# A recommendation tower on eight cores: an eleventh one-hot table, shorter last steps, and the third layer in one VectorE instruction

## The chip, the cores and the metric

The kernel runs on all 8 cores of one Trainium2 chip. Each core computes 256 of the 2,048 samples, with no exchange between cores. The metric is the device time of the slowest core in microseconds. Engines are TensorE (PE), VectorE (DVE), ScalarE (ACT), GpSimd (POOL) and SyncE (SP).

## What is computed

For each sample, 27 embedding rows of 128 floats are looked up, one from each of 27 tables (nine of 1,000 rows, nine of 1,250, eight of 12,500 and one of 125,000). All 351 pairwise dot products and 16 context features go through three dense layers (367 to 512 to 256 to 1).

```
e = jnp.stack([tbl_f[ids[:, f]] for f in range(27)], axis=1)
dot = jnp.einsum('bnd,bmd->bnm', e, e)
z = dot[:, iu, ju]                       # upper triangle, 351 pairs
h = jnp.concatenate([z, dense_ctx], axis=1)
h = jnp.maximum(h @ W_top1 + b_top1, 0.0)
h = jnp.maximum(h @ W_top2 + b_top2, 0.0)
y = h @ W_top3
```

(The reference writes out the 27 lookups one by one; everything is fp32.)

## The kernel before

A core's 256 samples are two tiles of 128. An embedding arrives in one of two ways.

*One-hot tables.* The `NO` = 10 smallest tables are loaded whole. For each, the ids are first spread over all partitions by a matmul with a picker (`spread_ids`, line 355). Then a one-hot matrix is made by comparing them with row numbers (VectorE, line 716, some parts on ScalarE, lines 606 and 609). Then TensorE multiplies table and one-hot, 128 rows (a chunk) at a time, for both tiles at once (256 columns, line 377). Tables of equal chunk count are taken in pairs: units 0 to 3 are pairs of 1,000-row tables (8 chunks each), unit 4 is the ninth of those, unit 5 one table of 1,250 rows (10 chunks). Unit 0 is multiplied in fp32. The others are split into a high half, which ScalarE converts (line 616), and a low half, which VectorE subtracts (`make_lo`, line 724), and take two passes of the faster fp32r matmul, high and then low. `DVE_RUNS` lists the chunks that one VectorE instruction compares.

*Gathered tables.* GpSimd issues indirect DMAs of 128 rows each (line 340), with the index from `ids`. Between two of them stands a memset of a spacer (line 335), except ahead of the first six. For each tile one gather fetches a "wide" slot for all 128 samples; the other 16 slots come in steps of samples, 4 gathers to a step of 32 samples. The last steps of tile 1 have 16 samples and 2 gathers each. There are 34 gathers. TensorE transposes what has arrived (line 389, wide slots line 397).

Both kinds are moved out of PSUM (line 556) into `et`, which holds 32 columns for each sample. `RING` is the order of these units, and `BANK_OF` their banks. Then come, for each tile: the gram matmuls, four samples each (line 424), in 8 batches of 16 samples over four banks (`gram_batch`); copies out of PSUM by ScalarE and VectorE (line 566); transposes on VectorE that bring samples onto partitions (lines 732 and 735); copies that pick the pairs (lines 578, 583, 588); a transpose back on TensorE (line 439); layer 1 (line 442), relu (lines 742 and 667), layer 2 with its outputs on partitions (line 481), relu with a bias per partition (line 667, and 742 for one of them), layer 3 as two matmuls with one output row (line 492), a copy (lines 698 and 803) and one store (line 317).

The order on each engine is written out by hand, and semaphores tie the engines together. The gram phase of tile 0 starts when the last one-hot unit has been moved (`gram_ready`):

```
wait_moved(pe, max([("oh", NU - 1), ("tg", k, r)] + WIDES[k], key=RING.index))
```

TensorE begins with matmuls on zeros (line 430), four, then the first spread, then six more. All other spreads for units 1 to 3 follow at once, and then unit 0. SyncE issues the loads of the tables, the weights and the context in one queue.

## Time and profile before

| | |
|---|---|
| Timed runs (3) | median 76.32 us, 75.77 to 76.45 |
| The profiled execution | 75.1 us, its span 73.1 us on the slowest core |
| Spans of the eight cores | 71.6 to 73.1 us |
| PE busy | 63.9 us (87%), 450 matmul records |
| DVE busy | 45.6 us (62%), 62 instructions |
| ACT busy | 44.4 us (61%), 73 instructions |
| POOL busy | 48.7 us (67%), 70 instructions |
| DMA | 4,268 packets, 9.06 MB |

The span runs from the first to the last instruction on a core; the execution's own time is 2.0 us longer. Matmuls are pipelined, so a busy PE is not a PE at its peak, and an fp32 matmul stands in the records as two. Rows of the timeline give the start in microseconds from the span's start, the duration, the engine, the line, the instruction, what it writes and reads, the shapes, how many such rows follow each other, and in brackets how long the engine was idle before and who ended that. PEld is TensorE's weight load, SPq the issue of a DMA by SyncE.

### The profile page before, as it was taken

How to read it: one execution, taken by the hardware profiler on the slowest of the kernel's cores; microseconds unless marked ns; L12 is line 12 of the kernel's file. 1: busy time of each engine (PE TensorE's matmuls, PEld its weight loads, DVE VectorE, ACT ScalarE, POOL GpSimd, SP SyncE). 2: the span in 40 equal slices, each digit the busy share in tenths (PEclk: the TensorE clock that was granted, in tenths of full speed). 3: DMA queues.
4: the chain of work that ended last, by engine and by line, in shares of the span. 5: the costliest groups of instructions: out<-in, count | busy, mean ns of one | idle time of the engine just before them, and what ended most of it. 6: DMA issues, size and time to landing. Idle time of an engine off the chain costs nothing.

```text
span 73.1 us, 1222 instructions; the slowest of 8 cores (71.6 to 73.1 us)
## 1 busy us (share of the span) xinstructions
PE 63.9 (87%) x450; PEld 58.4 (80%) x450; DVE 45.6 (62%) x62; ACT 44.4 (61%) x73; POOL 48.7 (67%) x70
## 2 busy tenths in 40 slices
PE   3999999999999999959989999589299958869980
PEld 3888888887999998949969999479199948749940
DVE  1279999599099999999401645875724190581321
ACT  2930599900949999999362596578705394551420
POOL 6787878897889789788987888888788810000000
PEclk9999999999999999999999999999999999999999
DMA  0759899999999896212011211111122110000000
GB/s 0 173 120 269 278 294 294 307 262 343 318 370 312 249 343 270 74 36 67 5 36 49 58 49 36 40 36 36 36 56 56 45 36 0 0 0 0 0 0 1
DMA packets 4268, 9.06 MB, mean 124 GB/s; under 512 B 1659, under 2 KB 1926, under 8 KB 4262
## 3 DMA queue, kind: packets, MB, share of 16 engines
q1 hardware_dynamic: 3154, 6.74, 28.5%
q0 software_dynamic: 1088, 2.23, 11.8%
q8 instruction: 3, 0.05, 0.3%
q14 instruction: 3, 0.02, 0.1%
q10 hardware_dynamic: 20, 0.01, 0.0%
HBM read 8.98 MB, written 0.00 MB: 123 GB/s over the span
## 4 chain that ended last, share of the span: by engine, by line
POOL 63%; issue 13%; PE 12%; DMA 6%; DVE 2%; ACT 1%; POOLq 0%; DVEq 0%
POOL gath L340 48%; POOL spacer L335 15%; PE p_gram L442 4%; DMA gath<-in_gather_tbl,idx 4%; DMA idx_parts<-in_ids_gather 3%; PE p_ring L492 2%; PE p_a L481 1%; PE p_gram L424 1%; PE p_ring L481 1%; DVE raw_then_products L566 1%; PE p_b L481 1%; DVE raw_then_products L732 1%; PE p_a L439 1%; PE p_ring L389 1%; ACT raw_then_products L667 1%
## 5 line engine op out<-in xcount | busy, mean ns | idle before, releaser
L340 POOL DMA_INDIRECT gath<-in_gather_tbl,idx x34 | 36.1, 1061 | 9.4 <-POOL spacer L335 5.7
L566 DVE COPY raw_then_products<-p_gram 32x216 f32<-32x216 f32 (+1 forms) x18 | 8.8, 489 | 12.8 <-PE p_gram L424 11.7
L424 PE MATMUL p_gram<-et 128*128 128x108 f32 x128 | 15.7, 277 | 0.5 <-ACT et L556 0.3
L424 PEld LDWEIGHTS p_gram<-et 128*128 128x128 f32 x128 | 14.9, 192 | 0.9 <-issue 0.9
L556 ACT COPY et<-p_ring 128x512 f32<-128x512 f32 (+2 forms) x11 | 9.2, 893 | 5.0 <-PE p_ring L389 4.9
L724 DVE TENSOR_TENSOR table_lo<-raw_then_products,table_hi 128x1024 fp32r<-128x1024 f32 (+1 forms) x8 | 9.8, 1252 | 2.5 <-issue 2.5
L566 ACT COPY raw_then_products<-p_gram 32x216 f32<-32x216 f32 (+1 forms) x18 | 8.7, 481 | 4.2 <-PE p_gram L424 3.4
L335 POOL MEMSET spacer<- 128x320 f32 x28 | 10.6, 379 | 0.0
L556 ACT COPY et<-p_gram 128x512 f32<-128x512 f32 (+1 forms) x6 | 5.4, 940 | 6.3 <-PE p_gram L377 6.2
L377 PE MATMUL p_gram<-onehot,raw_then_products 128*128 128x256 f32 x32 | 9.0, 451 | 0.0
L377 PEld LDWEIGHTS p_gram<-onehot,raw_then_products 128*128 128x128 f32 x32 | 7.3, 233 | 1.5 <-issue 0.2
L616 ACT CAST table_hi<-raw_then_products 128x1024 fp32r<-128x1024 f32 (+1 forms) x8 | 8.4, 1087 | 0.0
L377 PE MATMUL p_gram<-onehot,table_hi 128*128 128x256 f32 x50 | 7.2, 288 | 0.8 <-ACT et L556 0.8
L442 PE MATMUL p_gram<-raw_then_products,w 126*128 126x128 f32 x48 | 6.2, 278 | 1.4 <-ACT raw_then_products L651 1.4
L716 DVE TENSOR_TENSOR onehot<-p_b,rowno 128x2048 fp32r<-128x2048 f32 (+1 forms) x4 | 7.4, 1882 | 0.0
L377 PEld LDWEIGHTS p_gram<-onehot,table_hi 128*128 128x128 f32 x50 | 6.4, 191 | 1.2 <-ACT et L556 1.0
L442 PEld LDWEIGHTS p_gram<-raw_then_products,w 126*128 126x128 f32 x48 | 5.7, 191 | 1.8 <-issue 1.6
L377 PE MATMUL p_gram<-onehot,table_lo 128*128 128x256 f32 x50 | 7.1, 285 | 0.1
L716 DVE TENSOR_TENSOR onehot<-p_gram,rowno 128x2048 fp32r<-128x2048 f32 x3 | 6.8, 2283 | 0.0
L377 PEld LDWEIGHTS p_gram<-onehot,table_lo 128*128 128x128 f32 x50 | 6.4, 191 | 0.4 <-DVE table_lo L724 0.4
L716 DVE TENSOR_TENSOR onehot<-p_a,rowno 128x1024 fp32r<-128x1024 f32 (+1 forms) x4 | 5.8, 1485 | 1.0 <-PE p_a L355 1.0
L389 PE MATMUL p_ring<-ident,gath 128*128 128x128 f32 x28 | 4.5, 279 | 2.0 <-DMA gath<-in_gather_tbl,idx 2.0
(61 smaller groups left out, 68.2 us busy)
## 6 DMA issues: line engine op xcount, KB each, us to landing
raw_then_products<-in_onehot_tbl SPq DMA_DIRECT2D x8, 512.0 KB
w<-in_w SPq DMA_DIRECT2D x3, 256.0 KB
raw_then_products<-in_onehot_tbl SPq DMA_DIRECT2D x1, 640.0 KB
gath<-in_gather_tbl,idx POOLq DMA_INDIRECT x34
w<-in_w SPq DMA_DIRECT2D x1, 512.0 KB
raw_then_products<-in_onehot_tbl SPq DMA_DIRECT2D x2, 128.0 KB
raw_then_products<-in_onehot_tbl SPq DMA_DIRECT2D x1, 256.0 KB, 5.0
idx_parts<-in_ids_gather SPq DMA_DIRECT2D x1, 34.0 KB, 1.9
```

What stands on the lines that cost most here:

```text
L335: pool.memset(spacer[:, 0:SPACERS[number]], 0.0).then_inc(spaced, 1)
L340: pool.indirect_dma_start(gath[:, number, :], None, a["gather_tbl"], bass.IndirectOffsetOnAxis(ap=idx[:, number:number + 1], axis=0)).then ...
L377: last = nc.tensor.matmul(out, table[:, c * EMB:(c + 1) * EMB], chosen.bitcast(fp32) if t < F32_TABLES else chosen, start=(p == 0 and c == ...
L389: last = nc.tensor.transpose(bank(unit)[:, i * TILE:(i + 1) * TILE], gath[:, GATHERS.index(("step", k, r, i)), :], ident[:, :])
L424: last = nc.tensor.matmul(p_gram[u % GRAM_BANKS][:, q * 4 * FEATS:(q + 1) * 4 * FEATS], stat, mov, start=True, stop=True)
L442: out = nc.tensor.matmul(l1_sums[m], w1[0:K1, b, m * 128:(m + 1) * 128], zt[:, k, b, :], start=(b == 0), stop=(b == NB - 1))
L481: last = nc.tensor.matmul(l2_sums[k][m], w2[:, c, m * 128:(m + 1) * 128], h1[:, k, c, :], start=(c == 0), stop=(c == H1 // 128 - 1))
L556: copy(dst, src).then_inc(ring_moved, 1)
L566: last = copy(dst.rearrange("p (b q) m -> p b q m", b=n), src)
L616: nc.scalar.copy(table_hi[t % TABS][:, 0:CHUNKS[t] * EMB], raw(t)).then_inc(hi_made, 1)
L716: nc.vector.tensor_tensor(onehot_chunks(u, c0, run), p_ids[u][:, 0:width].unsqueeze(1).to_broadcast([128, run, width]), rowno[:, column:co ...
L724: nc.vector.tensor_tensor(table_lo[t % TABS][:, 0:width], raw(t), table_hi[t % TABS][:, 0:width].bitcast(fp32), ALU.subtract).then_inc(lo_ ...
```

## The change

- `NO` becomes 11: one more table of 1,250 rows is taken by one-hot and joins unit 5, which becomes a pair. The gathers fall to 16 slots, so there is no wide slot and there are 32 gathers. Spacers stand ahead of all but the first three.
- The last steps of tile 1 are 16, 8 and 8 samples (1 gather for each 8), the last two gram batches 8 samples each (`GRAM_GROUPS`), and VectorE moves the last step.
- TensorE begins unit 0 right after seven warming matmuls; the spreads for units 2, 1 and 3 stand among unit 0's chunks (`SPREADS_AMONG_CHUNKS`). Some banks change.
- Layer 2 takes the activations as the stationary operand and the weights as the moving one, so samples are on partitions and 256 outputs along the columns; its bias comes by a matmul with a row of ones. VectorE then forms relu, product with `w3` and sum in one instruction for each tile, and the result is stored in two DMAs, one element from each partition.

```diff
-NO = 10
+NO = 11
-DVE_RUNS = [(0, 0, 2), (0, 2, 2), (0, 4, 4), (1, 0, 4), (1, 4, 4), (2, 0, 4), (3, 0, 4), (3, 4, 4), (4, 4, 4), (5, 0, 5), (5, 5, 5)]
+DVE_RUNS = [(0, 0, 2), (0, 2, 2), (0, 4, 4), (1, 0, 4), (1, 4, 4), (2, 0, 4), (3, 0, 4), (3, 4, 4), (4, 4, 4), (5, 0, 3), (5, 3, 3), (5, 6, 4)]
-STEPS = [[(0, 32), (32, 32), (64, 32), (96, 32)], [(0, 32), (32, 32), (64, 32), (96, 16), (112, 16)]]
+STEPS = [[(0, 32), (32, 32), (64, 32), (96, 32)], [(0, 32), (32, 32), (64, 32), (96, 16), (112, 8), (120, 8)]]
-LATER_WARMERS = 6
-SPACERS = [0] * 6 + [320] * (len(GATHERS) - 6)
+LATER_WARMERS = 7
+SPREAD_ORDER = [0, 2, 1, 3, 4, 5]
+SPREADS_AMONG_CHUNKS = {(0, 2): 2, (0, 5): 1, (1, 0): 3}
+SPACERS = [0] * 3 + [320] * (len(GATHERS) - 3)
+GRAM_GROUPS = [[range(4 * b, 4 * b + 4) for b in range(BATCHES)],
+               [range(4 * b, 4 * b + 4) for b in range(BATCHES - 1)] + [range(28, 30), range(30, 32)]]
...
-        before_gram = (p_gram[0], p_gram[1], p_ring[0], p_ring[1])
+        before_gram = (p_gram[0], p_ring[0], p_gram[1], p_ring[1])
...
+                            if p == 0 and (t, c) in SPREADS_AMONG_CHUNKS:
+                                spread_ids(SPREADS_AMONG_CHUNKS[(t, c)])
...
-            for u in range(1, 4):
-                spread_ids(u)
...
+            def layer2_bias(k):
+                nc.tensor.matmul(l2_sums[k], ones[0:1, :], b2[0:1, :], start=True, stop=False)
+
+            def layer2(k):
                 for c in range(H1 // 128):
                     wait_h1(pe, k, c)
+                    last = nc.tensor.matmul(l2_sums[k], h1[:, k, c, :], w2[:, c, :], start=False, stop=(c == H1 // 128 - 1))
+                last.then_inc(l2_filled, 1)
...
-            layer2(0, 0)
             gram_batches(7)
-            layer2(0, 1)
+            transpose_step(1, 5)
+            layer2_bias(0)
+            gram_batches(8)
+            layer2(0)
             layer1_last_tile()
-            layer2(1, 0, 1)
-            layer3(1)
+            layer2_bias(1)
+            layer2(1)
...
+            def layer3(k):
+
+                dve.wait_ge(l2_filled, k + 1)
+                if k == 1:
+                    dve.wait_ge(y_ready, 1)
+                nc.vector.scalar_tensor_tensor(h2_by_w3[:, :], l2_sums[k], 0.0, w3[:, :], ALU.max, ALU.mult, accum_out=y_sb[:, k:k + 1]).then_inc(y_ready, 1)
...
-            dve.wait_ge(l2_filled, 4)
-            relu(h2[:, 1, 1, :], l2_sums[1][1], b2[:, 1:2]).then_inc(h2_ready["dve"], 1)
-            dve.wait_ge(l3_filled, 2)
-            nc.vector.tensor_copy(y_sb[0:1, TILE:2 * TILE], l3_sums[1]).then_inc(y_ready, 1)
+            layer3(0)
+            layer3(1)
...
-            sp.wait_ge(y_ready, TILES)
-            sp.dma_start(a["out"], y_sb[0:1, :]).then_inc(out_stored, 16)
+            for k in range(TILES):
+                sp.wait_ge(y_ready, k + 1)
+                sp.dma_start(a["out"][:, k * TILE:(k + 1) * TILE].rearrange("o p -> p o"), y_sb[:, k:k + 1]).then_inc(out_stored, 16)
```

What stands in a row on TensorE at its beginning, before the change (zeros: warming; row_picker: spreads; raw_then_products: unit 0, one row for each fp32 matmul):

```order
L430 MATMUL p_gram<-zeros 128x128 x4
L355 MATMUL p_a<-ids_exact,row_picker 128x256 x2
L430 MATMUL p_gram<-zeros 128x128 x6
L355 MATMUL p_b<-ids_exact,row_picker 128x256 x2
L355 MATMUL p_gram<-ids_exact,row_picker 128x256 x4
L377 MATMUL p_gram<-onehot,raw_then_products 128x256 x16
```

And there in the changed kernel:

```order
L434 MATMUL p_gram<-zeros 128x128 x4
L358 MATMUL p_a<-ids_exact,row_picker 128x256 x2
L434 MATMUL p_gram<-zeros 128x128 x7
L382 MATMUL p_gram<-onehot,raw_then_products 128x256 x2
L358 MATMUL p_gram<-ids_exact,row_picker 128x256 x2
L382 MATMUL p_gram<-onehot,raw_then_products 128x256 x3
L358 MATMUL p_b<-ids_exact,row_picker 128x256 x2
L382 MATMUL p_gram<-onehot,raw_then_products 128x256 x3
L358 MATMUL p_gram<-ids_exact,row_picker 128x256 x2
L382 MATMUL p_gram<-onehot,raw_then_products 128x256 x8
```

The spread into `p_b`, for unit 1, moved from right behind the warming to behind five matmuls of unit 0 and the spread for unit 2.

On VectorE, the last builds ahead of the gram phase, before the change (`onehot`: a build; `table_lo`: a low half; from line 566 on: copies of the gram phase):

```order
L716 TENSOR_TENSOR onehot<-p_a,rowno 128x1024
L724 TENSOR_TENSOR table_lo<-raw_then_products,table_hi 128x1024
L716 TENSOR_TENSOR onehot<-p_b,rowno 128x1280 x2
L724 TENSOR_TENSOR table_lo<-raw_then_products,table_hi 128x1280
L566 COPY raw_then_products<-p_gram 32x8x27 x8
```

And in the changed kernel:

```order
L705 TENSOR_TENSOR onehot<-p_a,rowno 128x1024
L713 TENSOR_TENSOR table_lo<-raw_then_products,table_hi 128x1024
L705 TENSOR_TENSOR onehot<-p_b,rowno 128x1536 x2
L705 TENSOR_TENSOR onehot<-p_b,rowno 128x2048
L713 TENSOR_TENSOR table_lo<-raw_then_products,table_hi 128x1280 x2
L562 COPY raw_then_products<-p_gram 32x8x27 x8
```

Unit 5's build grew from 2,560 to 5,120 columns, and a second low half of 1,280 follows the first.

On TensorE, the last steps of tile 1 before the change (`ident,gath`: transposes of gathered rows; `et`: gram; line 481: layer 2 of tile 0; line 439: transposes of tile 1's products):

```order
L424 MATMUL p_gram<-et 128x108 x8
L389 MATMUL p_ring<-ident,gath 128x128 x2
L481 MATMUL p_ring<-raw_then_products,w 128x128 x4
L424 MATMUL p_gram<-et 128x108 x4
L481 MATMUL p_ring<-raw_then_products,w 128x128 x4
L439 MATMUL p_a<-ident,prod 126x128
L492 MATMUL p_ring<-raw_then_products,w 1x128 x2
```

And in the changed kernel:

```order
L428 MATMUL p_gram<-et 128x108 x8
L394 MATMUL p_ring<-ident,gath 128x128
L428 MATMUL p_gram<-et 128x108 x2
L394 MATMUL p_ring<-ident,gath 128x128
L481 MATMUL p_ring<-b,ones 128x256
L428 MATMUL p_gram<-et 128x108 x2
L486 MATMUL p_ring<-w,raw_then_products 128x256 x4
L443 MATMUL p_a<-ident,prod 126x128
```

The last 16 samples now come in two rounds of transpose, move and gram instead of one, and layer 2 of tile 0 stands behind both.

## Rows read from the trace of the kernel before

**Rows 1.** The page, chain that ended last: shares of the span by engine and line.
```profile
POOL gath L340 48%; POOL spacer L335 15%; PE p_gram L442 4%; DMA gath<-in_gather_tbl,idx 4%; DMA idx_parts<-in_ids_gather 3%; PE p_ring L492 2%; PE p_a L481 1%; PE p_gram L424 1%; PE p_ring L481 1%; DVE raw_then_products L566 1%; PE p_b L481 1%; DVE raw_then_products L732 1%; PE p_a L439 1%; PE p_ring L389 1%; ACT raw_then_products L667 1%
```

**Rows 2.** The chain in order of time: start, duration, what.
```profile
57.87 2.52 DMA gath<-in_gather_tbl,idx
...
60.87 0.89 PE p_ring L481 x8
...
70.17 0.38 ACT raw_then_products L667
```

**Rows 3.** Waits from 46 to 61: total us, times, longest.
```profile
PE p_ring L389 <- DMA gath<-in_gather_tbl,idx: 1.6, 3, 0.8
```

**Rows 4.** Timeline of VectorE, 8.5 to 36.
```profile
8.57 4.48 DVE L716 TENSOR_TENSOR onehot<-p_b,rowno 128x2048 fp32r<-128x2048 f32 x2
13.87 2.36 DVE L724 TENSOR_TENSOR table_lo<-raw_then_products,table_hi 128x1024 fp32r<-128x1024 f32 x2 [0.82 <-issue]
...
20.09 2.36 DVE L724 TENSOR_TENSOR table_lo<-raw_then_products,table_hi 128x1024 fp32r<-128x1024 f32 x2 [1.65 <-ACT table_hi L616]
22.36 4.48 DVE L716 TENSOR_TENSOR onehot<-p_gram,rowno 128x2048 fp32r<-128x2048 f32 x2
...
31.30 2.88 DVE L716 TENSOR_TENSOR onehot<-p_b,rowno 128x1280 fp32r<-128x1280 f32 x2
34.10 1.48 DVE L724 TENSOR_TENSOR table_lo<-raw_then_products,table_hi 128x1280 fp32r<-128x1280 f32 x1
```

**Rows 5.** Timeline of all engines, 20 to 50, around the end of the one-hot work.
```profile
22.25 1.10 ACT L556 COPY et<-p_gram 128x512 f32<-128x512 f32 x1 [1.25 <-PE p_gram L377]
...
34.70 1.36 PE L377 MATMUL p_gram<-onehot,table_hi 128*128 128x256 f32 x10
...
35.90 1.36 PE L377 MATMUL p_gram<-onehot,table_lo 128*128 128x256 f32 x10
...
37.30 0.60 ACT L556 COPY et<-p_gram 128x256 f32<-128x256 f32 x1 [1.75 <-PE p_gram L377]
...
38.04 3.79 PE L424 MATMUL p_gram<-et 128*128 128x108 f32 x32 [0.34 <-issue]
```

**Rows 6.** Timeline of TensorE on core 6, 7 to 36.
```profile
7.77 7.17 PE L377 MATMUL p_gram<-onehot,raw_then_products 128*128 128x256 f32 x32
...
34.15 1.44 PE L377 MATMUL p_gram<-onehot,table_lo 128*128 128x256 f32 x10 [0.53 <-DVE table_lo L724]
```

**Rows 7.** Timeline of GpSimd, core 1 again.
```profile
5.70 0.94 POOL L340 DMA_INDIRECT gath<-in_gather_tbl,idx  x1 [0.27 <-issue]
...
10.94 0.95 POOL L340 DMA_INDIRECT gath<-in_gather_tbl,idx  x1 [0.27 <-POOL spacer L335]
...
12.54 0.95 POOL L340 DMA_INDIRECT gath<-in_gather_tbl,idx  x1 [0.27 <-issue]
...
34.45 1.95 POOL L340 DMA_INDIRECT gath<-in_gather_tbl,idx  x1 [0.27 <-POOL spacer L335]
```

**Rows 8.** Timeline of TensorE, 3.9 to 18.
```profile
3.99 2.93 PE L430 MATMUL p_gram<-zeros 128*128 128x128 f32 x12
6.85 0.79 PE L355 MATMUL p_b<-ids_exact,row_picker 10*128 10x256 f32 x2
...
8.42 9.46 PE L377 MATMUL p_gram<-onehot,raw_then_products 128*128 128x256 f32 x32
```

**Rows 9.** Timeline of all engines, 50 to 73.2: the last steps and the end.
```profile
59.19 1.77 ACT L566 COPY raw_then_products<-p_gram 32x216 f32<-32x216 f32 x4 [0.28 <-PE p_gram L424]
...
62.81 0.69 ACT L566 COPY raw_then_products<-p_gram 32x108 f32<-32x108 f32 x2 [0.59 <-PE p_gram L424]
...
64.83 0.60 PE L492 MATMUL p_ring<-raw_then_products,w 128*1 128x128 f32 x4
...
70.40 0.35 DVE L742 TENSOR_SCALAR raw_then_products<-p_b,b 128x128 f32<-128x128 f32 x1 [1.49 <-PE p_b L481]
...
71.54 0.32 SPq L317 DMA_DIRECT2D out_y<-y_sb  x1
```

**Rows 10.** Timeline of SyncE, 8 to 12.
```profile
8.09 0.62 SPq L310 DMA_DIRECT2D prod<-in_ctx  x1
```

More of the change, by code:

```diff
@@ L287, in build @@
         l1_sums = [p[:, 0:TILE] for p in p_gram]
-        l2_sums = [[p[:, 0:TILE] for p in banks] for banks in ((p_ring[1], p_ring[0]), (p_a, p_b))]
-        l3_sums = [p_ring[k][0:1, 2 * TILE:3 * TILE] for k in range(TILES)]
+        l2_sums = [p[:, 2 * TILE:2 * TILE + H2] for p in (p_ring[0], p_a)]
         def relu1_by(k, m):
@@ L416, in gram_batch @@
                         pe.wait_ge(gram_moved[e], u - GRAM_BANKS + 1)
-                if k == 1 and b >= GRAM_BANKS:
+                if k == 1 and GRAM_BANKS <= b < GRAM_BANKS + H1 // 128:
                     wait_h1(pe, 0, b - GRAM_BANKS)
-                for q in range(GRAM_MM):
-                    g = GRAM_MM * b + q
+                for q, g in enumerate(GRAM_GROUPS[k][b]):
                     stat = et[:, k, 128 * g:128 * (g + 1)]
@@ L727, in turn_a @@
             def turn_a(k):
-                dve_waits_gram(BATCHES * (k + 1))
+                dve_waits_gram(sum(ALL_BATCHES[:k + 1]))
                 for m0, m1 in ((0, HALF), (HALF, FA), (FA, FA + HALF - 1)):
@@ L788, in _ @@
             sample_products(0)
-            for b in range(0, GRAM_BANKS, 2):
-                evacuate(1, b, 2)
+            evacuate(1, 0, 2)
             move_turned(0)
+            evacuate(1, 2, 2)
             dve.wait_ge(weights_loaded, 64)
```

67 lines of the change are left out of this document (26 added, 41 removed).

## The prediction

> **What bounds the kernel now.** I read the chain of waits first. It gives GpSimd 63% of the span: 48% the gathers of line 340, 15% the spacers between them [rows 1]. It goes from gather to gather until the last one, which starts at 57.87 and takes 2.52 us to land, and from there through TensorE, VectorE and ScalarE to the end [rows 2]. The profiled execution took 75.1 us, 2.0 more than its span of 73.1.
>
> A chain shows only what ended last, so I then read how far behind the gathers the arithmetic runs. In the list of waits, TensorE waits for gathers three times after 46 us, 1.6 us in all, 0.8 at most [rows 3]. That is all the distance between the chain shown and a second one: VectorE builds the one-hot matrices and low table halves. It idles 0.82 us before 13.87 and 1.65 before 20.09, and then works without a gap until 35.58 [rows 4]. TensorE takes the last low half at 35.90, 0.3 after it is made. ScalarE moves the result in 0.60 from 37.30, and at 38.04 the first gram matmul starts [rows 5]. All of tile 0 waits for that start, and with it the banks and engines that tile 1 needs. On core 6 the picture is sharper: there TensorE idles 0.53 us for the last low half [rows 6]. So VectorE is the bound ahead of the gram phase, by a little.
>
> **GpSimd.** With 11 one-hot tables 16 slots are gathered and the wide unit is empty: 32 gathers for 34. A gather without a spacer comes 1.21 after the one before (0.94 and 0.27 at 5.70), one with a spacer 1.60 (10.94 to 12.54) [rows 7]. Six were without and 28 with; now 3 and 29. That is 3 x 1.21 less and 1.60 more, 2.0 us earlier: the last starts near 55.8 and lands near 58.4. A gather that starts under a low-half subtraction of line 724 takes up to 1.95 us for 0.95 (34.45, under the subtraction at 34.10) [rows 4, 7]; the eleventh table adds a subtraction of 1.48, so the gain may be smaller by up to 1.0.
>
> The Trainium skill (SBUF — State Buffer, "Who interferes with whom") says that a VectorE instruction with both inputs in SBUF shuts out GpSimd's reads until it ends. By that rule up to 1.48 could come off the gathers' gain instead of 1.0. The trace agrees with the kind of it (1.95 against 0.95) and shows no stall that long.
>
> **The start on TensorE.** One warming matmul more (two records of 0.24: 2.93 over 12) moves the end of the warming from 6.85 to 7.3 [rows 8]; unit 0 starts there instead of at 8.42. But the spread of ids for unit 1, on which VectorE's second build waits, was issued at 6.85, long before VectorE was free at 8.57. Now it stands behind five fp32 matmuls of unit 0 and the spread for unit 2. Their pace differs between cores: 32 records took 9.46 us on core 1 and 7.17 on core 6 [rows 6, 8], an average of 0.30 and 0.22. Core 1's average holds records at 0.22 too, so its slow ones are near 0.43, twice that. Five matmuls are ten records: 2.2 us or 4.3. With two spreads of 0.3 to 0.5 each, VectorE's second build starts between 10.3 and 12.7. I take 11.0: the ten-row spreads that broke up TensorE's full-width work from 6.85 to 8.42 are spread out now, and most cores should reach the fast pace sooner. From 11.0, two builds 4.48, two low halves 2.36, a build 2.3 and two low halves 2.36 [rows 4] give 22.5. Before, the build of unit 3 started at 22.36. So 2.5 us of delay fill the two idle times (2.47) and cost nothing net. The ends are -1.2 (everything fast) and +1.8 (12.7).
>
> **The eleventh table.** Unit 5 has 5,120 columns for 2,560. Two instructions of 1,280 took 2.8 (31.30 to 34.10), and by 2.24 for 2,048 columns the new three take 5.6 [rows 4]: 2.8 more, of which TensorE's distance of 0.3 is taken off. The low half of table 9 is then ready near 38.4, and nothing hides any of that, since VectorE has no gap. Behind this low half stood one pass of ten matmuls, 1.2 us (34.70 to 35.90) [rows 5]; now stand three, 3.6 us, and VectorE's new low half (1.48) lies beside them. ScalarE moves 512 columns (1.10, as at 22.25) for 256 (0.60) [rows 5]; its own new conversion of table 10 lies ahead of the waits, where it had time. Sum: 2.8 - 0.3 + 2.4 + 0.5 = +5.4. The gram phase starts at 43.4 instead of 38.04.
>
> **Tile 1's last steps.** Of the 1.6 us of gather waits I give back 0.7: the last is covered anyway by ScalarE's copies from 59.19 to 60.96 [rows 9], the first is followed by work in ScalarE's queue that isn't free earlier. Against it stands the new last step, which no longer ends in a gather's shadow: one more round of a move (under 0.6), two gram matmuls (0.5) and copies (under the 0.69 at 62.81 [rows 9]), while the round before gets shorter by half of each. With the hand-overs I take 0.8 more. Net +0.1, ends -0.9 and +0.8. Layer 2 of tile 0 stays beside the copies.
>
> **The end.** Removed: tile 0's third layer on TensorE (0.60 at 64.83 [rows 9], partly beside ScalarE's copy for which the next matmul waits; I take 0.15 between 0 and 0.6), and relu, two matmuls and copy at the end, 70.17 to 71.54, 1.4 us [rows 2, 9]. Added: a bias matmul of 256 columns straight on the path. By 0.89 for four of 128 columns [rows 2] it is 0.45. And VectorE's one instruction: no such row exists. The relu over 128 columns takes 0.35 [rows 9], 128 more at the builds' pace (2.24 for 2,048) 0.14, so 0.5, up to 0.9 if the accumulator needs a second pass. With 0.1 to hand over: -0.15 - 1.4 + 0.45 + 0.6 = -0.5. Tile 0's instruction hides under layer 2 of tile 1. The store becomes 4 bytes from each of 128 partitions. SyncE issued the old one-row store in 0.32 and the 128-partition load of ctx in 0.62 [rows 9, 10]: +0.3, ends 0 and +0.8, as its landing is not shown.
>
> The Trainium skill (DMA: Bandwidth & Descriptors, Specifications) says that pieces below 512 B are done by read-modify-write. No row here shows what that costs; it points to the upper end.
>
> **The sum.** 5.4 + 0.1 - 0.5 + 0.3 = +5.3: 80.4 us by the profiled execution's 75.1. The timed runs' median is 76.32, 1.2 above it. Part of that may be gathers that land later, which would no longer show, so I add 0.9: **81.3 us**, 6.5% slower.
>
> **The rivals.**
> (a) *The change does what it says, and the gathers stay the bound.* For it: the chain of waits [rows 1]. Landing 2.0 earlier, one transpose and its move for two (0.5), the end 0.5, the store 0.3: 76.3 - 2.0 - 0.5 - 0.5 + 0.3 = 73.6. Against it: it needs 5 us of room ahead of the gram phase, and [rows 3] show 1.6. Chance 0.05.
> (b) *The builds close up.* VectorE starts its second build at 8.57 and never idles, which takes 2.5 off: the gram phase starts 2.9 later, all 1.6 of the waits are given back, the end gives 0.5 and the store costs nothing: 77.1, 1% slower. Against it: the spread for unit 1 now stands behind a matmul that waits for the build before. Chance 0.05.
> (c) *The slow pace lasts on the slowest core*: the build of unit 1 at 12.7, +1.8: 83.1. For it: core 1 [rows 8]. Chance 0.15.
> (d) *Partly filled*: the fast pace on every core (-1.2) and most waits given back (-0.8): 79.3. Chance 0.15. The forecast itself keeps 0.60.
>
> **How the numbers follow.** A measurement here tells about 1% from no change. (a) is faster, 0.05; (b) I count as the same, 0.05; the forecast, (c) and (d) are slower, 0.90. The range takes in (c), (d) and the tail's bounds: 78.8 to 83.3. (a) and (b) stay outside.
>
> **What would show it.** Right: first gram matmul near 43.4; VectorE idle 1.5 to 4 us before the build of unit 1 and then without a gap to the low half of table 10 near 40; no wait of TensorE for a gather after 43; a chain of waits through the one-hot work; last gather issued near 55.8; the last VectorE instruction near 0.5 us. Wrong: TensorE waiting for the last gathers, a gram phase that starts before 41, a chain on GpSimd to its end, or a store that takes microseconds.

## The result, and the profile after

The changed kernel took 90.02 us in the median of four runs (88.37 to 94.22), the kernel before 76.04 beside it. The ratio is 1.168, 95% interval 1.150 to 1.186. The prediction was 81.3 us, 78.8 to 83.3: the direction was right, and the size was wrong by more than the range allowed. Two of the four runs (90.99 and 94.22) fell into a slower state of the chip, so ratios leave such runs out, here and below, and a difference to the changed kernel starts from its other two, 88.37 and 89.05.

The profiled execution took 89.05 us, of which the slowest core, core 6, spans 87.3 us, 14.2 more than the 73.1 of before. Here are the head of its page, the row of the granted clock, the DMA row and the chain that ended last.

```profile
span 87.3 us, 1232 instructions; the slowest of 8 cores (84.9 to 87.3 us)
...
PEclk9999999999999999955599999999999999999655
DMA  0999999999996784211121111200000000000000
...
PE 64%; DVE 16%; ACT 5%; issue 4%; DVEq 0%
PE p_gram L382 16%; PE p_gram L428 14%; PE p_ring L382 9%; DVE onehot L705 8%; PE p_gram L446 7%; PE p_gram L434 6%; DVE table_lo L713 5%; ACT et L550 2%; PE p_a L486 2%; PE p_ring L486 2%; DVE raw_then_products L562 2%; PE p_ring L394 1%; PE p_gram L358 1%; PE p_a L358 1%; ACT raw_then_products L562 1%
```

Two things are to be seen. GpSimd, 63% of the old chain [rows 1], is gone from it, as predicted: the last gather now starts at 54.80 instead of 57.87 [rows 2]. And there are three fives in the clock's row, which a slice of 2.2 us shows when TensorE has half of its clock. Before there were none. (The 6 and the fives at the row's end lie in the wait for the store.)

The 14.2 us, core 6 now against core 1 before (the slowest of each), divide at two points. The first matmul of the pair dots (the gram phase) came 8.1 us later (46.17 for 38.04 [rows 5]). From there to the last instruction of VectorE it was 32.7 us, where it had been 33.5 to the issue of the store at 71.54 [rows 9]. Behind that the span goes on for 8.4 us instead of 1.6. So +8.1, -0.8, +6.8.

**Ahead of the pair dots.** TensorE on core 6, by its timeline: start, duration, group; the idle time ahead of it stands in brackets.

```profile
33.96 0.52 PE L382 MATMUL p_gram<-onehot,table_hi 128*128 128x256 f32 x3
35.38 0.62 PE L382 MATMUL p_gram<-onehot,table_hi 128*128 128x256 f32 x3 [0.89 <-DVE onehot L705]
37.57 1.22 PE L382 MATMUL p_gram<-onehot,table_hi 128*128 128x256 f32 x4 [1.58 <-DVE onehot L705]
38.97 2.50 PE L382 MATMUL p_gram<-onehot,table_lo 128*128 128x256 f32 x10 [0.17 <-DVE table_lo L713]
41.27 2.33 PE L382 MATMUL p_gram<-onehot,table_hi 128*128 128x256 f32 x10
43.41 1.56 PE L382 MATMUL p_gram<-onehot,table_lo 128*128 128x256 f32 x10
44.80 0.60 PE L394 MATMUL p_ring<-ident,gath 128*128 128x128 f32 x4
46.17 2.01 PE L428 MATMUL p_gram<-et 128*128 128x108 f32 x16 [0.77 <-ACT et L550]
```

Ten matmuls took 1.36 us before [rows 5]. Now they take 2.50 and 2.33, and 1.56 for the last ten. The table of stretches gives the clock of the same core: us, then busy time with the count for PE, PEld, DVE, ACT and POOL, then granted clock, DMA share and GB/s.

```profile
34.00:37.00 3.00, 1.10 (x8) 0.69 (x6) 3.00 (x2) 1.52 (x3) 2.46 (x5) 1.00 0.20 57
37.00:39.00 2.00, 1.25 (x5) 0.96 (x5) 2.00 (x3) 0.00 (x0) 1.73 (x3) 0.51 0.13 33
39.00:41.00 2.00, 2.00 (x9) 2.00 (x10) 1.32 (x1) 0.00 (x0) 1.73 (x3) 0.50 0.14 41
41.00:43.40 2.40, 2.40 (x13) 2.40 (x12) 0.00 (x0) 0.00 (x0) 2.04 (x4) 0.50 0.11 31
43.40:45.00 1.60, 1.60 (x13) 1.60 (x13) 0.00 (x0) 0.00 (x0) 1.33 (x2) 0.86 0.15 41
```

From 34 to 37 TensorE works for 1.10 of 3.00 us, since it waits for VectorE's builds of unit 5. At 37 the clock falls to 0.50, which is 1.2 of 2.4 GHz, and it comes back at about 43.9, when TensorE has been fully busy since 39. The three passes of unit 5 that stand behind the builds fall into just this stretch.

**Behind the last sum.** The end of core 6 by its timeline, then the instruction that stores and SyncE's wait for it.

```profile
76.63 2.64 SPq L320 DMA_DIRECT2D out_y<-y_sb  x2
78.46 0.42 DVE L781 SCALAR_TENSOR_TENSOR raw_then_products<-p_a,w 128x256 f32<-128x256 f32 x1 [1.86 <-PE p_a L486]
78.81 0.08 DVE L781 DVE_READ_ACCUMULATOR raw_then_products<-p_a,w 128x1 f32 x1
```

```profile
L320 SPq DMA_DIRECT2D out_y<-y_sb x2: 344/348/351, 76.6 to 78.9; - x2
...
DMA to landing us min/median/max: 7.6/7.8/8.0
```

```profile
SPq L143 <- DMA out_y<-y_sb: 7.6, 1, 7.6
```

The issue costs 0.35 us, as the 0.32 of before [rows 9]. But each of the two DMAs, 128 pieces of 4 bytes, lands 7.6 to 8.0 us later. The DMA view from 79.2 to 80.2 holds all 144 packets of the second, and from 80.4 to 86 there is none:

```profile
DMA packets 144, 0.00 MB, mean 1 GB/s; under 512 B 144, under 2 KB 144, under 8 KB 144
```

So the engines have moved everything by 80.2, and SyncE hears of it at about 87. The Trainium skill (DMA: Bandwidth & Descriptors, "Anatomy of one DMA — SWDGE (gpsimd) path") says of a DMA issued by GpSimd that its semaphore fires only when the last byte is confirmed in the target memory, and that HBM is the heaviest target. This store was issued by SyncE; the trace agrees with the order of the two, with 6.5 to 7 us between them. Why that grows with small pieces no row shows.

### The profile page after: what moved, and what is told of

It is laid out like the page before. It is cut to its first block, busy times and chain, and to the rows that moved or that the text cites. A ratio compares the mean times of both kernels' runs of the same rounds, so it can differ in the third digit from the quotient of the medians.

```text
span 87.3 us, 1232 instructions; the slowest of 8 cores (84.9 to 87.3 us)
## 1 busy us (share of the span) xinstructions
PE 69.9 (80%) x451; PEld 61.8 (71%) x451; DVE 50.5 (58%) x69; ACT 44.0 (50%) x70; POOL 46.0 (53%) x69
## 4 chain that ended last, share of the span: by engine, by line
PE 64%; DVE 16%; ACT 5%; issue 4%; DVEq 0%
PE p_gram L382 16%; PE p_gram L428 14%; PE p_ring L382 9%; DVE onehot L705 8%; PE p_gram L446 7%; PE p_gram L434 6%; DVE table_lo L713 5%; ACT et L550 2%; PE p_a L486 2%; PE p_ring L486 2%; DVE raw_then_products L562 2%; PE p_ring L394 1%; PE p_gram L358 1%; PE p_a L358 1%; ACT raw_then_products L562 1%
## 5 line engine op out<-in xcount | busy, mean ns | idle before, releaser
L343 POOL DMA_INDIRECT gath<-in_gather_tbl,idx x32 | 32.9, 1028 | 9.0 <-POOL spacer L338 7.9
L562 DVE COPY raw_then_products<-p_gram 32x216 f32<-32x216 f32 (+2 forms) x20 | 9.2, 458 | 14.8 <-PE p_gram L428 14.6
L705 DVE TENSOR_TENSOR onehot<-p_b,rowno 128x2048 fp32r<-128x2048 f32 (+1 forms) x5 | 10.1, 2072 | 3.1 <-PE p_b L358 3.1
L562 ACT COPY raw_then_products<-p_gram 32x216 f32<-32x216 f32 (+2 forms) x20 | 9.0, 451 | 5.2 <-PE p_gram L428 5.0
L550 ACT COPY et<-p_gram 128x512 f32<-128x512 f32 x5 | 5.4, 1088 | 10.3 <-PE p_gram L382 10.3
L382 PE MATMUL p_ring<-onehot,table_hi 128*128 128x256 f32 x56 | 8.4, 291 | 0.1
L382 PE MATMUL p_ring<-onehot,table_lo 128*128 128x256 f32 x56 | 7.9, 285 | 0.4 <-DVE table_lo L713 0.4
L382 PEld LDWEIGHTS p_ring<-onehot,table_lo 128*128 128x128 f32 x56 | 7.2, 191 | 0.6 <-DVE table_lo L713 0.6
L382 PEld LDWEIGHTS p_ring<-onehot,table_hi 128*128 128x128 f32 x56 | 7.2, 191 | 0.4 <-DVE onehot L705 0.3
L434 PE MATMUL p_gram<-zeros 128*128 128x128 f32 x22 | 5.4, 436 | 1.3 <-DVE zeros L734 1.3
```

The costliest lines, as they stand in the source:

```text
L343: pool.indirect_dma_start(gath[:, number, :], None, a["gather_tbl"], bass.IndirectOffsetOnAxis(ap=idx[:, number:number + 1], axis=0)).then ...
L382: last = nc.tensor.matmul(out, table[:, c * EMB:(c + 1) * EMB], chosen.bitcast(fp32) if t < F32_TABLES else chosen, start=(p == 0 and c == ...
L434: nc.tensor.matmul(bank[:, 0:TILE], zeros[:, :], zeros[:, :], start=True, stop=True)
L550: copy(dst, src).then_inc(ring_moved, 1)
L562: last = copy(dst.rearrange("p (b q) m -> p b q m", b=n), src)
L705: nc.vector.tensor_tensor(onehot_chunks(u, c0, run), p_ids[u][:, 0:width].unsqueeze(1).to_broadcast([128, run, width]), rowno[:, column:co ...
```

## The experiments

Medians are of all runs of a kernel. The experiments came in four groups, and the kernel before took 75.58 us (median) beside e1 to e4, 75.24 beside e5, e6, e7 and e9, 75.57 beside e8, e10, e11 and e12, and 76.30 beside e13 to e15. Times compare well only within a group; across groups I go by the ratio to the kernel before, or by the cores. A kernel's time is that of its slowest core, so I also read the cores one by one.

### The store

```diff
e1_row_store, against the changed kernel
+ nc.tensor.transpose(p_b[0:TILES, 0:TILE], y_sb[:, 0:TILES], ident[:, :])
+ nc.vector.tensor_copy(zeros[0:TILES, 0:TILE], p_b[0:TILES, 0:TILE])
- sp.dma_start(a["out"][:, k * TILE:(k + 1) * TILE].rearrange("o p -> p o"), y_sb[:, k:k + 1])
+ sp.dma_start(a["out"].rearrange("o (k p) -> (o k) p", k=TILES), zeros[0:TILES, 0:TILE])

e2_store_alone, against the kernel before (zeros stored for the results)
- sp.dma_start(a["out"], y_sb[0:1, :])
+ sp.dma_start(a["out"][:, k * TILE:(k + 1) * TILE].rearrange("o p -> p o"), y_column[:, k:k + 1])
```

> The changed kernel, but the two columns of results are transposed by TensorE, copied by VectorE and stored as two pieces of 512 bytes in one DMA instead of 256 pieces of 4 bytes in two. Theory (the pieces of 4 bytes land late): the stretch from VectorE's last sum to the end of the span falls from 8.4 us to about 2.4 (0.3 transpose, 0.3 copy, 1.6 to 1.8 for issue and landing as in the kernel before), so the span from 87.3 to about 81.5 and the time from 89.0 to about 83. Rival (the landing is slow for a reason that isn't the size of the pieces, such as traffic of the eight cores at the end or a store that follows another): it stays at 7 to 9 us, and the time at 88 to 90.

> The kernel before, whole, but at its end it stores two columns of zeros in pieces of 4 bytes from 128 partitions, issued together, instead of its row of results (so the output leaves the results out). Theory (the pieces alone cost it): the wait for the landing rises from 0.9 us to 6.5 to 7.8, the span from 73.1 to 79 to 80.5, the time to 81 to 82.5. Rival (the slow landing needs the rest of the change): the span stays at 73 to 74.5.

e1 took 83.42 us (82.77 to 83.61), a ratio of 1.106 (1.097 to 1.115) for the changed kernel's 1.168. That is 4.7 us less by the ratios and 5.4 by the profiled executions (83.61 for 89.05), although it adds a transpose and a copy to the path, which take 0.65 us. From VectorE's last sum to the end of the span it is now 2.2 to 2.3 us, where the eight cores of the changed kernel have 6.8 to 8.6. e2 took 83.76 us in one run, and its slowest core had also lost its clock at 37 us. The others span 78.1 to 80.6 us. On them the first matmul of the pair dots stands at 36.4 to 38.3 as before, and SyncE waits 6.1 to 8.7 us. SyncE's waits for the store, of e1 and of e2:

```profile
SPq L143 <- DMA out_y<-zeros: 0.9, 1, 0.9
```

```profile
SPq L138 <- DMA out_y<-y_column: 6.2, 1, 6.2
```

So the cost of the store is shown from both sides. What in it is slow, two kernels tell:

```diff
e11_sixteen_pieces, against the kernel before (the last 16 results are zeros)
+ sp.dma_start(a["out"][:, 0:PER_CORE - 16], y_sb[0:1, 0:PER_CORE - 16])
+ sp.dma_start(a["out"][:, PER_CORE - 16:PER_CORE].rearrange("o p -> p o"), y_column[:, :])

e12_pieces_of_one_row, against the kernel before
+ for k in range(TILES):
+     sp.dma_start(a["out"][:, k::2], y_sb[0:1, k::2], ...)
```

> The kernel before, whose output row is stored up to its last 16 samples as before, and the last 16 as zeros from 16 partitions, in 16 pieces of 4 bytes (the results of these 16 samples are left out). Theory A (a store from many partitions in 4-byte pieces lands late because of how many pieces there are): 16 of 128 pieces, so 0.9 to 1.7 us of waiting instead of 6 to 8, time 75.5 to 76.5. Theory B (it is the size of a piece, or that a piece comes from a partition of its own, and not the number): 6 to 8 us of waiting, time 81 to 84.

> The kernel before, whose output row is stored from its one partition by two DMAs of 128 pieces of 4 bytes (every second sample each) instead of by one of 1 KB. Theory A (the number of pieces, or their size, makes the store land late): SyncE waits 6 to 8 us for it and the time is 81 to 84 us. Theory B (it is that every piece comes from a partition of its own): about 0.9 to 1.5 us, time 75.2 to 76 us.

e11 took 76.42 us; SyncE waits 1.0 us on seven cores and 2.1 on the eighth. e12 took 84.94 us with waits of 5.7 to 6.4. On core 0 of each:

```profile
SPq L138 <- DMA out_y<-y_column: 1.0, 1, 1.0
```

```profile
SPq L138 <- DMA out_y<-y_sb: 5.9, 1, 5.9
```

Theory A holds: with pieces of 4 bytes it is how many there are, and not from how many partitions they come. Pieces between 4 and 512 bytes were not tried.

### The clock in unit 5's waits

```diff
e3_kept_busy, against the changed kernel: matmuls on zeros in a free bank
+ KEPT_BUSY = {(0, 3): 5, (0, 6): 7, (1, None): 3}
+ if u == NU - 1 and i == 0 and (p, c) in KEPT_BUSY:
+     keep_warm(p_gram[3], KEPT_BUSY[(p, c)])
```

> The changed kernel with 5, 7 and 3 matmuls on zeros that fill TensorE's three waits for VectorE in the last one-hot unit (from 34.5 to 39 us). Theory (the granted clock falls to half because TensorE stands idle in these waits): the clock stays at 1.0 from 37 to 44 us, the thirty matmuls of the last three passes take 3.8 us instead of 6.0, the first gram matmul starts 2 to 2.5 us earlier (near 43.9 instead of 46.2), and the time falls by 2 to 2.5 us to 86.7 to 87.2. Rival (the clock falls from load, or at a fixed place): the clock is at 0.5 there again and the time stays within 0.5 us of 89 or rises by the added matmuls.

e3 took 88.79 us (88.55 to 92.95), a ratio of 1.177 (1.170 to 1.184): as long as the changed kernel, and not the 2 us less that the theory has. But the granted clock is 1.00 on all eight cores from 34 to 47 us. On core 1 the timeline of TensorE reads:

```profile
37.99 1.43 PE L387 MATMUL p_gram<-onehot,table_lo 128*128 128x256 f32 x10
39.26 1.36 PE L387 MATMUL p_gram<-onehot,table_hi 128*128 128x256 f32 x10
40.46 1.36 PE L387 MATMUL p_gram<-onehot,table_lo 128*128 128x256 f32 x10
41.66 0.60 PE L399 MATMUL p_ring<-ident,gath 128*128 128x128 f32 x4
43.03 3.79 PE L433 MATMUL p_gram<-et 128*128 128x108 f32 x32 [0.77 <-ACT et L555]
```

The pair dots start at 43.03, where the prediction had them (43.4). Half of the cores come out so, at 42.97 to 44.02 with spans of 82.8 to 84.2; the others lose the time at one of two other places. On cores 0 and 2 the matmuls of the start never reach the fast pace before 17 us, VectorE's second build starts at 13.85 and 13.69 (11.83 on core 6 of the changed kernel), and the pair dots at 46.2 to 46.4. On cores 5 and 6 the clock falls late, near 68 us. The row of the clock on core 6, in 40 slices of the span:

```profile
PEclk9999999999999999999999999999999659999755
```

The 6 and 5 are the late fall, the last three digits the wait for the store. Eight cores draw from these cases in every run and the slowest sets the time: one cure did not move the time of the chip. e5 has the row store too:

> The changed kernel with both edits together: the output stored as two rows of 512 bytes, and fifteen matmuls on zeros in TensorE's two waits for the last builds. Theory (the store and TensorE's clock are two separate losses, which add): the store as rows gave 83.4 us with the clock still at half speed from about 38 to 43 us; on the cores of the run with zeros where the second build began before 11.1 us, the first matmul of the pair dots began at 43.0 to 44.0 instead of 44.5 to 46.3. So 83.4 less 1.5 to 2.4: 81.0 to 82.0 us, with the granted clock at 1.00 from 34 to 47 us on all cores. Rival (the time is set by what comes later, the gathers or the tail, and a faster TensorE there is absorbed): 83.0 to 83.8 us although the clock stays at 1.00. Second rival (the start decides: where the second build begins at 13.7 us, as on two cores of the run with zeros, all is 2.5 us later): 83.5 us or more on those cores, with the last sum of VectorE about 32.6 us behind the first pair-dot matmul on all.

It took 82.82 us (82.59 to 83.59), between the numbers of the theory and of the rivals; its ratio is 1.106 (1.095 to 1.117), the same as that of e1, so on the chip the zeros gained nothing. Core by core the theory is true, and so is the start that the second rival names. Cores 1, 4 and 5 span 78.1 to 78.2 us. Cores 2 and 6, whose second build starts at 13.4, span 80.8. Cores 0, 3 and 7, whose clock falls in the tail, 80.0 to 81.0; there it is 34.5 us from the pair dots to the last instruction of VectorE, and 33.1 on the others.

### The start

```diff
e6_row_busy_spreads_first, against e5: the spreads of units 1 to 3 in the old place
- SPREADS_AMONG_CHUNKS = {(0, 2): 2, (0, 5): 1, (1, 0): 3}
+ for u in range(1, 4):
+     spread_ids(u)
```

> As the kernel before in this job, and the spreads of units 1 to 3 issued ahead of unit 0's passes, in the old order, with six later warmers instead of seven. Theory: the second build then begins at 8.6 to 9.0 us as in the kernel before, instead of at 10.5 to 13.9, but VectorE's later builds wait for what they waited for in the kernel before (units' passes, 0.8 and 1.6 us), so that about 1.5 us of the 2 to 5 us is kept: the first pair-dot matmul at 42.0 to 43.0 and a time of 79.5 to 81.0 us, with a spread over the cores under 1 us. Rival (the start is not what holds the builds; the units' passes on TensorE are): the first pair-dot matmul no earlier than in the kernel before, time within 0.5 us of it.

83.67 us (83.17 to 84.94). The second build starts at 8.6 to 9.1 on every core, up to 5 us earlier, but the pair dots only at 42.4 to 44.9. The gain is lost at two places. On core 2 VectorE waits 2.19 us at 20.72 for a conversion of ScalarE, which stands behind unit 0 on TensorE (10.19 us for its 32 records there). On core 4 the last low halves start 2.0 us earlier than in e5 (34.61 for 36.60), but TensorE waits 2.44 us for a gather at 31.40, and the zeros, 3.1 us of its time, then stand on its path: the pair dots start 11.9 us behind the transposes of that gather, on both cores. Of this expectation only the start of the second build came true; the time and the spread over the cores (77.3 to 81.3) did not.

### Without the eleventh table

```diff
e4_ten_tables, against the changed kernel (e7_ten_row has e1's store as well)
- NO = 11
+ NO = 10
- (5, 0, 3), (5, 3, 3), (5, 6, 4)]
+ (5, 0, 5), (5, 5, 5)]
```

> The changed kernel with ten one-hot tables instead of eleven (34 gathers, the wide slots back, the bank order of the kernel before), all else as changed. Theory (the eleventh table costs VectorE 2.8 us and TensorE 2.4 behind it, and with it the wait that drops the clock): the first gram matmul starts at 37.5 to 39 instead of 46.2, the last gather again ends the chain, the span is 79 to 81 with the slow store, 6 to 8 below 87.3. Rival (the moved spreads are the larger part): the first gram matmul starts at 40 or later and the span is above 82.

> The changed kernel with ten one-hot tables and the output stored as two rows of 512 bytes: what is left of the change is the order of the spreads, the three spacers more, the steps of 8 and the new second and third layer. Theory (the store costs 6 to 6.6 us in it too): the run with ten tables and the store in 4-byte pieces took 84.4 to 86.0, so 78.0 to 79.5 us. It is 2.5 to 4 us over the kernel before, which then comes from the start (second build at 11 to 13.6 us instead of 8.6) and not from the eleventh table. Rival (ten tables without the slow store are no slower than before): 75.0 to 76.5 us.

e4 took 85.98 us (84.44 to 90.32, three runs), e7 79.74 (79.29 to 80.01; ratio 1.060, 1.052 to 1.069). The rest of the change, with no eleventh table and no slow store, still costs 4.5 us. It isn't the start: on e7 the pair dots begin at 37.7 to 39.0 on six cores (36.0 to 38.2 before), and later only on cores 2 and 6, whose clock fell near 35. And in e4 the three cores whose second build came last, at 13.4 to 13.6, have their pair dots at 40.0 to 40.8, the rival's number, but their last sum at 74.4 to 75.3, where the others have 73.6 to 75.6: the late start is absorbed. I had blamed the start, and that was wrong. On core 1, which kept its clock throughout, the end reads, first GpSimd's last gather, then TensorE:

```profile
59.16 0.95 POOL L344 DMA_INDIRECT gath<-in_gather_tbl,idx  x1 [0.27 <-POOL spacer L339]
```

```profile
60.91 0.27 PE L395 MATMUL p_ring<-ident,gath 128*128 128x128 f32 x1
62.41 0.67 PE L429 MATMUL p_gram<-et 128*128 128x108 f32 x4 [1.22 <-issue]
62.91 0.27 PE L395 MATMUL p_ring<-ident,gath 128*128 128x128 f32 x1
63.11 0.69 PE L482 MATMUL p_ring<-b,ones 1*128 1x256 f32 x2
64.08 0.70 PE L429 MATMUL p_gram<-et 128*128 128x108 f32 x4 [0.28 <-DVE et L553]
64.62 1.91 PE L487 MATMUL p_ring<-w,raw_then_products 128*128 128x256 f32 x8
```

The last gather is 1.3 us later than before (57.87 [rows 2]), since three more gathers have a spacer ahead of them. And the shorter steps make TensorE wait 1.22 us where it had worked: the groups of two wait for ScalarE's move of the step, which stands in its queue behind the copies of two banks. Before, layer 2 of tile 0 ran in that time; now it stands behind both steps. In the changed kernel it is the same wait, 1.21 us at 68.05. On core 0 the clock falls right behind it, and the last of these rows becomes

```profile
63.84 3.55 PE L487 MATMUL p_ring<-w,raw_then_products 128*128 128x256 f32 x8
```

### The clock in the last tile

```diff
e10_tail_kept_busy, against e7
+ keep_warm(p_b, 4)
  gram_batches(7)
  ...
+ keep_warm(p_b, 1)
  gram_batches(8)
```

> The run with ten tables and the row store (79.74 us), with four matmuls on zeros ahead of the eighth group of pair dots of the last tile and one ahead of the ninth, in TensorE's waits of 1.22 and 0.28 us there. In the run without them the granted clock fell to half at 63 to 65 us on six of eight cores, and the eight matmuls of the second layer took 3.55 us there instead of 1.91. Theory (these waits take the clock away): the clock stays at 1.00 from 58 us on on all or nearly all cores, their spans are 1.4 us shorter, and the time is 78.0 to 78.6 us (cores whose clock falls at 38 us stay). Rival (the clock falls whatever TensorE does there, or the zeros hold up the groups): 79.3 us or more.

78.14 us (77.48 to 78.65); ratio 1.040 (1.031 to 1.049) for 1.060, which is 1.5 us. The mean clock is 0.997 or more on all cores. On core 0:

```profile
59.75 1.06 PE L435 MATMUL p_b<-zeros 128*128 128x128 f32 x8
61.10 0.69 PE L429 MATMUL p_gram<-et 128*128 128x108 f32 x4 [0.30 <-ACT et L555]
...
63.35 1.91 PE L487 MATMUL p_ring<-w,raw_then_products 128*128 128x256 f32 x8
```

The wait is no shorter, but it is filled, and the second layer has its 1.91 us again. The theory holds, in place and size.

### Parts of the change alone

```diff
e8_steps_and_layers, against e7: start and spacers as before
+ SPACERS = [0] * 6 + [320] * (len(GATHERS) - 6)
+ LATER_WARMERS = 6
+ SPREAD_ORDER = [0, 1, 2, 3, 4, 5]

e9_layers_alone, against the kernel before: the new second and third layer, stored as in e1
+ nc.vector.scalar_tensor_tensor(h2_by_w3[:, :], l2_sums[k], 0.0, w3[:, :], ALU.max, ALU.mult, accum_out=y_sb[:, k:k + 1])
```

> The run with ten tables and the row store, and also the spreads of the ids, the warmers and the spacers as in the kernel before: the steps of 8 and the new layers are all that is left of the change. In the run with ten tables and the row store the last gather began at 59.16 us on core 1, in the kernel before at 57.87; from there to the last sum of VectorE it was 14.45 us, in the kernel before 13.36 to its last copy. Theory (three spacers more put the gathers 1.3 us later; the steps of 8 add a wait of 1.2 us on TensorE that is longer than what they save; the clock falls after it): last gather at 57.7 to 58.0 again, time 79.7 less 1.0 to 1.5 = 78.2 to 78.8 us. Rival (the start and the spacers were all of it, and the steps of 8 cost nothing): 75.5 to 76.8 us.

> The kernel before with the new second and third layer alone (samples on partitions, one instruction of VectorE for each tile's third layer), the output turned by TensorE and stored as two rows of 512 bytes; tables, spreads, spacers and steps as before. Theory: in the kernel before, 2.3 us of relu, two matmuls and a copy stand between the last matmul of the second layer and the store; now 0.42 + 0.08 for the one instruction, about 0.35 for the transpose and its latency and 0.3 for the copy, so 0.3 to 0.8 us less, 74.8 to 75.4 us against 75.6. Rival (the bias matmuls and the waits of the four products in a row on TensorE eat it): 75.5 to 76.3 us.

e8: 79.11 us, but scattered from 77.81 to 80.5. Its last gather starts at 57.4 to 57.9 on seven cores, as expected, and the cores whose clock never falls span 73.7 to 74.0 us (75.2 on core 0), where those of e7 have 75.5 and 75.7. Over all their runs such cores average 73.9 for 75.1, so the spacers and the start cost some 1.1 us, which the median hides behind the falls. e9: 77.17 us (75.8 to 79.19), ratio 1.016 (1.005 to 1.027): the expected gain of 0.3 to 0.8 didn't come. Undisturbed cores of e9 span 73.0 to 73.8 against 71.4 to 73.6 of the kernel before: with a store that lands in time, the one instruction of VectorE pays for the transposed output and no more.

e9 shows one thing more, which stands in every run with the new layers and which I had overlooked. TensorE waits 1.2 to 2.5 us for a gather near 31 us on seven cores of e9, and the clock of cores 3, 4 and 5 falls between 31 and 34. Up to there e9 differs from the kernel before only in what SyncE loads for the new layers, and in where tiles lie: `w3` is now read once for each of 128 partitions, 128 KB for 1 KB, and `b2` as one row. Core 5 of the kernel before and then of e9, the transposes at 31 us and the DMA view from 28 to 32 (packets, megabytes and share of SyncE's queue, then the median time of three gathers to their landing):

```profile
31.31 0.60 PE L389 MATMUL p_ring<-ident,gath 128*128 128x128 f32 x4
q1 hardware_dynamic: 35, 0.10, 6.0%
gath<-in_gather_tbl,idx POOLq DMA_INDIRECT x3, 2.6
...
33.99 1.12 PE L388 MATMUL p_ring<-ident,gath 128*128 128x128 f32 x4 [2.54 <-DMA gath<-in_gather_tbl,idx]
q1 hardware_dynamic: 357, 0.70, 52.3%
gath<-in_gather_tbl,idx POOLq DMA_INDIRECT x3, 5.7
```

The profiled runs with the old layers (before, e2, e11, e12, e14, e15) have no such wait over 0.2 us between 24 and 36 us on any core; all those with the new ones have some, up to 3.4. So the later loads are the likely cause, though no run changes them alone, and why 127 KB more keep the queue busy for so much longer is open.

### What is left, and two attempts at a faster kernel

The store, the clock in unit 5 and the clock in the last tile were found. Whether that is all was open.

```diff
e13_all_but_the_table, against e6: e10's zeros in the last tile
+ keep_warm(p_b, 4)
+ keep_warm(p_b, 1)

e14_before_kept_busy, against the kernel before
+ if unit[1] == 4:
+     keep_warm(p_gram[3], 4)

e15_fewer_spacers, against the kernel before
- SPACERS = [0] * 6 + [320] * (len(GATHERS) - 6)
+ SPACERS = [0] * 9 + [320] * (len(GATHERS) - 9)
```

> The changed kernel with eleven tables and every loss found so far removed: the row store, zeros in unit 5's waits and in the two waits of the last tile, and the spreads in the old order (the three extra spacers stay, since the gathers are off the path with eleven tables). Theory (what is then left over the kernel before is the eleventh table itself, in VectorE's and TensorE's work ahead of the pair dots): first matmul of the pair dots at 42.4 to 44.0 us against 38.0, 33.0 to 33.3 us from there to the last sum on all cores, a median of 80.5 to 81.8 us. Rival (the clock falls elsewhere instead, or the start spreads the cores as before): 82.5 us or more, as without the zeros in the last tile's waits (83.67).

> The kernel before with four matmuls on zeros ahead of unit 4, in the wait of 0.9 us there. In some runs of the kernel before one core has that wait at 1.3 us, its clock falls to half at 37 to 39 us, its first pair-dot matmul comes 4 us later (42.02 against 37.7 to 38.2) and the run takes 77 to 85 us. Theory (keeping TensorE busy there holds the clock): the undisturbed runs stay within 0.5 us of 75.5, and runs over 77 us become rarer than the 8 of 21 seen for the kernel before. Rival (zeros hold up unit 4): 75.8 to 76.5 us in all runs.

> The kernel before with nine gathers ahead of the first spacer instead of six: three spacers less. The changed kernel took three spacers more and its last gather began 1.3 us later for ten tables (59.16 against 57.87 us). Theory (each spacer costs 0.65 us of the gathers and they bound the last tile): last gather at 56.0 to 56.8 us and a time of 74.0 to 75.0 us. Rival (the gathers are held by what VectorE does, or the last tile waits for something else, such as moves and ScalarE): 75.2 to 76.0 us. Second rival (early gathers in a row slow VectorE's builds): 76 us or more.

e13 took 84.06 us (83.36 to 84.66), the rival's number. Cores 2, 3, 4 and 6 of its profiled run, whose clock never falls, span 77.9 to 78.2 us, with the pair dots at 43.0 to 43.3 and 33.1 us from there: 5 us over before, near the sum of the prediction, though with the old start, the row store and the zeros. Core 1 keeps its clock too and spans 79.6, with its pair dots at 44.69, behind a wait of 1.56 us for a gather. On cores 0, 5 and 7 the clock falls one unit earlier, and such a wait stands beside it (2.17, 2.59 and 3.37 us). Core 7:

```profile
32.37 1.11 PE L400 MATMUL p_gram<-ident,gath 128*128 128x128 f32 x4 [3.37 <-DMA gath<-in_gather_tbl,idx]
33.13 2.06 PE L388 MATMUL p_ring<-onehot,table_hi 128*128 128x256 f32 x8
34.99 1.91 PE L388 MATMUL p_ring<-onehot,table_lo 128*128 128x256 f32 x8
```

e14: 75.88 us, ratio 1.000 (0.995 to 1.006). Five of its 12 runs took over 77 us, and 5 of 17 of the kernel before: not rarer. None was over 78.1, where the kernel before had three from 79.5 to 80.3; that fits the theory and is too little to show it.

e15: 85.26 us, the second rival. Its cores 0 to 3 span 71.5 to 72.7, about 1 us less than before, with the last gather at 55.4 to 56.6: the theory's part. Cores 5 and 7 take 81 to 84 us in every run. On core 5 VectorE reads

```profile
28.81 2.36 DVE L724 TENSOR_TENSOR table_lo<-raw_then_products,table_hi 128x1024 fp32r<-128x1024 f32 x2 [10.37 <-issue]
```

where it had waited 1.65 us [rows 4]. TensorE stops between matmuls of one pass there and has half its clock from 24 to 35 us, and no row names the releaser, so what the early gathers take from these cores stays open. None of the kernels beats the kernel before.

## Why the prediction was wrong

**The store, "+0.3, ends 0 and +0.8, as its landing is not shown".** This is the step that failed. I priced the issue, 0.35 for 0.32, and treated the landing as if what isn't shown were small. It measured +6.8 on core 6 (8.4 for 1.6 behind the last sum), and 5.2 to 7.0 over the eight cores; e1 takes that stretch back to 2.2 to 2.3 us. The sentence of the Trainium skill (DMA: Bandwidth & Descriptors, Specifications) on pieces below 512 B stood beside it and pointed up; I left the upper end at 0.8, although no row bounded the landing of such a store from above.

**The eleventh table, "three, 3.6 us".** The sum of this part was 5.4, with the pair dots at 43.4. The builds came out as written: three of them in 5.62 us, low halves 2.89 for two, and the three passes started at 38.97. What failed is the pace of the passes: 6.0 us for 3.6, because TensorE had lost its clock in its own waits for the larger builds. I had counted the waits as idle time of an engine that isn't the bound, and used rows at full clock for the work behind them. From the first of the three passes to the first pair dot it is 7.20 us on core 6 and 5.04 on core 1 of e3, so the clock cost 2.2 there; from the low half of table 9 I had 5.0. e3 and e5 show the pair dots at 43.0 to 44.7 on the cores that keep the clock and start their second build by 12.0. The Trainium skill (TensorE: Matmul & The Clock Gate, "The HAM clock gate (the "warmup" mystery)") has the engine at half clock by default and at full clock by activity; the trace agrees, with two waits of 0.89 and 1.58 us ahead of the fall. By that rule these passes at half clock, 6.0 us, were a rival I should have priced.

**The start, 10.3 to 12.7, taken 11.0.** 11.83 on core 6, 10.8 to 11.9 on the changed kernel's cores, with no gap of VectorE behind it. The mechanism was right: the low halves of unit 5 start at 36.36 with the second build at 8.57 (e13, core 3) and at 36.40 with it at 10.80 (core 2 of the changed kernel), and only behind that they move with it, 37.43 for 11.83. So about the first 2.2 us of delay cost nothing, and the start carries the 0.5 that are left of core 6's 8.1 for 5.4. The upper end was short: e3 and e5 had 13.4 to 13.9 on two of eight cores.

**GpSimd, last gather near 55.8.** 54.80 on core 6, and nothing waits for it: right, and 1.0 better than I wrote.

**Tile 1's last steps, net +0.1.** On core 6 the stretch from the pair dots to the end of VectorE shrank by 0.8, for -0.4 by this term and the one below. That the two are near each other is luck. From the first pair dot to the first matmul of the smaller steps it was 23.60 us before (38.04 to 61.64) and is 21.88 now (46.17 to 68.05): all of the gather waits came back, 1.7 us and not 0.7. From there to the first transpose of the products it is 3.97 us for 2.93, so the new step cost 1.0 and not 0.8. I did not see the wait of 1.21 us, nor that the clock falls behind it on some cores (2 and 5 of the changed kernel, 34.1 and 34.3 us for 32.7), which e10, on ten tables, shows to be worth 1.5.

**The end, -0.5.** The price of VectorE's instruction was right, 0.42 and 0.08. The bias matmul took 0.62 for 0.45. But from that first transpose to the issue of the store it is 6.90 us (72.02 to 78.92) for 6.97 (64.57 to 71.54): 0.1 gained for 0.5, and e9 did not gain either.

**The loads of the new layers** have no term in the prediction. On core 6 of the changed kernel TensorE never waits for a gather, so they are no part of its miss. On cores 2, 4, 5 and 7 it waits 0.5 to 1.0 us near 31 us, while VectorE is the bound.

On core 6, then, the miss of 8.9 us in the span (14.2 for 5.3) is 6.5 from the store, 2.2 from the clock and 0.5 from the start, less 0.4 from the rest. The store's part is shown on the chip's time by e1. The clock's part is shown on single cores only: e5, which keeps the clock in unit 5 on all of them, has the ratio of e1, because its slowest cores lose as much to a late start (2 and 6) or to a wait for a gather and a fall in the last tile (3).

## What to carry to other kernels

A store's price is the time until it has landed, and it belongs on the path when it is the last instruction: count the pieces that go to memory, and turn a column into a row on the chip first (0.65 us here, where SyncE waited 5.7 to 8.7 us for small pieces and 0.9 for rows). When a change makes TensorE wait ahead of a dense stretch, price that stretch at half clock too, and fill the wait with matmuls on zeros if nothing useful fits; where the wait then goes away, the zeros themselves are on the path (3.1 us in e6). Count the loads that a new layout adds, even small ones. With eight cores the time is that of the unluckiest one, so read every core: a cure that works on six of eight need not move the time at all.

## What the runs showed of the hardware

- 128 pieces of 4 bytes to memory landed 7.6 to 8.0 us after issue, with all packets moved in the first 1.3; in e12 from a single partition SyncE still waited 5.7 to 6.4 us; 16 pieces took 1.0, and two of 512 bytes 0.9.
- TensorE's clock fell from 2.4 to 1.2 GHz after waits of 0.89 and 1.58 us with 0.62 us of matmuls between them, and on some cores after one of 1.22, and stayed there for 3 to 7 us, most of it full work. Core 1 of e7 had the same wait of 1.22 and kept its clock; which cores lose it changes from run to run.
- At the start the clock's row reads 1.00 while the same matmuls take 0.79 us for two on one core and 0.50 on another. Their durations, and not the row, tell the pace there: on the cores of e3 the fast pace came between 7 and 17 us.
- Three gathers more without a spacer gained 1 us on cores 0 to 3 and cost up to 10 on others, in all eight runs among cores 4 to 7.
- With SyncE's loads still at 0.70 MB between 28 and 32 us (0.10 before), three gathers took 5.7 us to their landing (median) for 2.6.
